# Two products of a seven-product scheme take turns matmul by matmul, and the order after them moves

## The diff under test

A11 and A12 are issued in one loop, a matmul of each in turn, after the waits of both. Behind them, in a slot with values, the order changes from S3, S2, values, S1, values, attend, S4, A22 to S3, values, S2, values, S1, attend, S4, A22. Slots without values keep their order apart from the turns. ScalarE's, VectorE's and GpSimd's programs are as before.

```diff
-            def product(r, e):
+            def product_bank(r, e):
...
+                return bank
+
+            def products(r, *es):
+
+                group, j = r // PAIRS, r % PAIRS
+                banks = [product_bank(r, e) for e in es]
                 for kk in range(2):
                     for i, (w, xs) in enumerate(((wqk_hi, x_hi), (wqk_hi, x_lo), (wqk_lo, x_hi))):
-                        last = nc.tensor.matmul(bank, w[:, e, kk, P * j:P * (j + 1)], xs[:, e, kk, :],
-                                                start=(e in (A11, A12, S3) and kk == 0 and i == 0),
-                                                stop=(kk == 1 and i == 2), skip_group_check=True)
-                last.then_inc({A12: side_ready, S3: diff_ready, A22: diff_ready}.get(e, chain_ready), 1)
+                        for e, bank in zip(es, banks):
+                            last = nc.tensor.matmul(bank, w[:, e, kk, P * j:P * (j + 1)], xs[:, e, kk, :],
+                                                    start=(e in (A11, A12, S3) and kk == 0 and i == 0),
+                                                    stop=(kk == 1 and i == 2), skip_group_check=True)
+                            if kk == 1 and i == 2:
+                                last.then_inc({A12: side_ready, S3: diff_ready, A22: diff_ready}.get(e, chain_ready), 1)
...
-                    for e in (A11, A12):
-                        product(r, e)
+                    products(r, A11, A12)
 
                     pe.wait_ge(probsT_saved, pair)
-                    for e in (S3, S2):
-                        product(r, e)
+                    products(r, S3)
                     if within:
                         values(group + within[0], 0)
+                        products(r, S2)
+                        values(group + within[0], 1)
                         if (k, p) == MIX_SLOT:
 
                             pe.wait_ge(side_done, chained(r) + 1)
                             mix_bias(1, acc[:, 3, :])
-                        product(r, S1)
-                        values(group + within[0], 1)
+                        products(r, S1)
                         attend(pair - 1, k)
                     else:
+                        products(r, S2)
                         attend(pair - 1, k)
-                        product(r, S1)
-                    product(r, S4)
-                    product(r, A22)
+                        products(r, S1)
+                    products(r, S4)
+                    products(r, A22)
```

## The program it belongs to

```python
qkv = (x @ Wqkv + bqkv).reshape(b, n, 3, h, dh)          # h = 16, dh = 32
scores = where(mask, einsum('bhnd,bhmd->bhnm', q, k) * scale, min)
y = einsum('bhnm,bhmd->bhnd', softmax(scores), v)
x = layernorm(x + (y @ Wproj + bproj))                   # twice, layer 0 and layer 1
```

## The kernel as it stood

| what | value |
|---|---|
| time, median of 3 | 1778.04 us |
| the profiled execution's own time | 1775.51 us |
| its span | 1773.7 us |
| TensorE busy | 1753.1 us (99%) |
| VectorE busy | 1470.9 us (83%) |
| ScalarE busy | 894.6 us (50%) |
| GpSimd busy | 807.7 us (46%) |
| granted TensorE clock | 0.999 |
| TensorE's waits for ScalarE's saves of the chain bank (L917) | 3.1 us in 4 waits |
| TensorE's waits for ScalarE's save of the transposed probabilities (L936) | 5.1 us in 5 waits |
| starts of 256-column matmuls, within a product | 1339.06, 1339.18 us |
| starts of the next one, the first of another bank | 1339.29 us |

### Profiler output for the unedited kernel

The page is one execution under the profiler, slowest core; times in us unless marked ns, Lnnn a source line. Parts: engine busy times, 40 slices in busy tenths (PEclk is TensorE's granted clock), DMA queues, the critical chain, the costliest instruction groups (busy, mean ns, idle before and its releaser), DMA issues.

```text
span 1773.7 us, 58702 instructions
## 1 busy us (share of the span) xinstructions
PE 1753.1 (99%) x25664; PEld 1501.9 (85%) x25664; DVE 1470.9 (83%) x1973; ACT 894.6 (50%) x1689; POOL 807.7 (46%) x768
## 2 busy tenths in 40 slices
PE   9999999999999999999999999999999999999997
PEld 8788888888888888888878888888888888888885
DVE  5688988888888888888868988888888888888887
ACT  5455544555544555545545555555455554455543
POOL 1455544445544455543325544554344554445511
PEclk9999999999999999999999999999999999999999
DMA  9123222222212222123333122221222212222111
GB/s 219 45 61 91 61 62 67 67 68 61 52 52 68 61 70 60 42 61 97 97 73 90 56 67 68 61 63 41 68 61 73 61 41 63 69 62 64 46 44 43
DMA packets 124525, 118.64 MB, mean 67 GB/s; under 512 B 8816, under 2 KB 88688, under 8 KB 124272
## 3 DMA queue, kind: packets, MB, share of 16 engines
q1 hardware_dynamic: 123632, 113.85, 26.0%
q10 hardware_dynamic: 640, 1.05, 0.3%
HBM read 81.31 MB, written 33.55 MB: 65 GB/s over the span
## 4 chain that ended last, share of the span: by engine, by line
PE 98%; DVE 1%; ACT 1%; issue 0%; POOL 0%; POOLq 0%; DVEq 0%
PE acc L566 33%; PE acc L622 19%; PE acc L714 14%; PE acc L670 7%; PE acc L719 7%; PE att L654 6%; PE att L690 5%; PE acc L595 5%; PE acc L731 1%; PE att L622 1%; ACT probsT L936 0%; PE acc L690 0%; DVE wqk_lo L1067 0%; ACT v_rows L931 0%; DVE row_max L1110 0%
## 5 line engine op out<-in xcount | busy, mean ns | idle before, releaser
L566 PE MATMUL acc<-x_hi,wqk_hi 128*128 128x256 f32 x1568 | 462.3, 295 | 3.1 <-ACT partial L917 3.1
L566 PE MATMUL acc<-x_hi,wqk_lo 128*128 128x256 f32 x1568 | 441.8, 282 | 0.0
L566 PE MATMUL acc<-x_lo,wqk_hi 128*128 128x256 f32 x1568 | 441.7, 282 | 0.0
L1305 POOL TENSOR_TENSOR var_eps<-mean_var,epsilon 128x1 f32<-128x1 f32 x128 | 25.4, 199 | 832.7 <-DVE mean_var L1144 832.7
L936 ACT ACTIVATE probsT<-acc 128x1024 f32<-128x1024 f32 x128 | 131.7, 1029 | 363.9 <-PE acc L670 363.8
L566 PEld LDWEIGHTS acc<-x_hi,wqk_hi 128*128 128x128 f32 x1568 | 295.4, 188 | 19.2 <-issue 2.5
L566 PEld LDWEIGHTS acc<-x_lo,wqk_hi 128*128 128x128 f32 x1568 | 296.3, 189 | 4.9 <-issue 0.2
L566 PEld LDWEIGHTS acc<-x_hi,wqk_lo 128*128 128x128 f32 x1568 | 294.5, 188 | 0.0
L917 ACT ACTIVATE partial<-acc,bias_qkv 128x256 f32<-128x256 f32 x336 | 157.8, 470 | 171.2 <-PE acc L566 171.2
L1112 DVE TENSOR_TENSOR probs<-probs,row_max 128x1024 f32<-128x1024 f32 x128 | 203.9, 1593 | 4.4
L714 PE MATMUL acc<-wvp_hi,yT_hi 128*128 128x512 f32 x512 | 203.6, 398 | 1.7 <-issue 1.1
(11 more groups left out here) (102 smaller groups left out, 3358.6 us busy)
## 6 DMA issues: line engine op xcount, KB each, us to landing
x_res<-in_x SPq DMA_DIRECT2D x64, 256.0 KB, 2.8
hidden<-x_res SPq DMA_DIRECT2D x64, 256.0 KB, 2.1
x_in<-hidden SPq DMA_DIRECT2D x64, 256.0 KB, 4.9
x_res<-hidden SPq DMA_DIRECT2D x64, 256.0 KB, 2.7
out<-x_res SPq DMA_DIRECT2D x64, 256.0 KB, 2.1
x_in<-in_x SPq DMA_DIRECT2D x60, 256.0 KB, 5.2
w_raw<-in_L_gnn_Wqkv SPq DMA_DIRECT2D x96, 64.0 KB, 2.0
w_raw<-in_L_gnn_Wqkv SPq DMA_DIRECT2D x16, 128.0 KB, 6.6
```

The costliest lines, as they stand in the source:

```text
L566: last = nc.tensor.matmul(bank, w[:, e, kk, P * j:P * (j + 1)], xs[:, e, kk, :], start=(e in (A11, A12, S3) and kk == 0 and i == 0), stop= ...
```

## A guess before measuring

TensorE, busy 99% of the span, was taken to bound the kernel with unchanged work. 1778 us plus 17 us of waits before S4 gave 1795 us, range 1785 to 1805; the added 0 to 4 us is not in that sum.

## On the chip

The kernel now needs 1.6% more time.

The changed kernel takes 1803.73 us (median, 1803.49 to 1803.93), against 1777.71 us of the kernel before in the same comparison. The medians lie 26.0 us apart, but single executions of the kernel before ran from 1775.23 to 1780.49 us. The ratio, estimated from the single executions, is 1.0161, with a 95% interval of 1.0149 to 1.0174: 1.6% slower, or 28.6 us on 1777.71 us. The profiled execution took 1803.76 us and its span is 1802.0 us, 28.3 us longer than before; the granted TensorE clock is 0.999 in both.

A forecast was written before the change was run, and what follows sets the result against it.

The forecast's parts named there:

- alternating the banks changes nothing: TensorE's matmuls of 256 columns start 0.12 us apart within a product and equally across a change of bank: no effect.
- The wait before S4: Last slot of a group: ScalarE's save of S1 ends 1.38 us later; TensorE waits 0.64 us, 26 times, 17 us.
- The other 86 slots: No blocks rounded there; about 0.2 us left between S1's save and S4; 0 to 4 us added for this thin margin.
- The step that failed: VectorE's later sums start about 1.4 us later; waits of 0.4 to 0.6 us and more absorb part; results wanted later.

## Review

### Why the prediction was wrong in size and right in its way

The main cause, outright: in 26 slots, the last of a group, the new order makes TensorE wait twice, 0.62 us before the product S4 and 0.50 us before the next slot's scores. TensorE was busy for 99% of the span, and nothing later made up for the waits: 26 x 1.12 = 29 us. The first wait comes from ScalarE, which saves S1 late because the late S2 starts its chain of work late. The second comes from VectorE, whose normalising of the probabilities now starts just behind a split on GpSimd (the low part of a block of x) instead of ahead of it and takes 2.12 us instead of 1.21 us. The time went from 1777.71 to 1803.73 us (ratio 1.0161). The prediction was 1795 us: it had the first wait and missed the second.

- **That alternating the banks changes nothing** was right. With A11 and A12 in sequence again and the new order kept the kernel took 1803.08 us, ratio 1.0160 to the kernel before, against 1.0161 with the turns. The starts of matmuls read across a change of bank in the trace before (0.11 us, and 0.12 us within a product) had said so.
- **The wait before S4** was right in mechanism and size. The prediction moved ScalarE's gapless chain from the save of S2 to the save of S1 by half a values step, and got 0.64 us for each of 26 slots, 17 us. The trace shows 0.62 us in 26 slots, 16 us. Letting ScalarE round two of the three blocks after the save of S1 took this wait away, and the kernel took 1775.67 us, ratio 1.0002 (the other wait went with it, as VectorE then starts earlier too and GpSimd's work has moved). Holding up only GpSimd, which leaves this wait, left 1789.63 us, ratio 1.0084, or 15 us.
- **The other 86 slots** were given 0 to 4 us for a thin margin, which the sum of 1795 us then left out. They lost nothing: from slot to slot all slots but the 26 are together 0.8 us shorter than before.
- **The step that failed** is the one on VectorE: that its later sums, about 1.4 us later, would be absorbed by its waits, with its results "wanted later still". The prediction says this of the other 86 slots, where it held, and for the 26 it adds no term for VectorE at all. There the sum behind the save of S1 begins 1.39 us later in the slot. TensorE itself is 0.62 us late by then, so 0.77 us of that count against the 1.31 us that VectorE had to spare before the scores. About 0.5 us would have been left: with GpSimd's later splits held until the normalising was done, that was measured, 0.52 us, and the wait was gone. But an instruction's length depended on what it ran against. The normalising of the probabilities (two inputs in on-chip memory) used to start 0.52 us ahead of a GpSimd split and took 1.21 us. Moved later, it starts 0.26 us behind that split and takes 2.12 us. Those 0.9 us are more than was left, and TensorE waits 0.50 us, 13 us in all. The trace before had shown the price in the same slot: the subtraction of the row maximum, 0.27 us behind another split, took 2.10 us.
- **The late S2 is not needed for this second wait.** With S2 back in its old place, and only S1 later, right ahead of attend, the wait before the scores stayed whole (11.6 us in 26, 1790.09 us, ratio 1.0086). With S2 back and GpSimd held the kernel took 1775.01 us, ratio 0.9998.
- **That 1803.73 us lies just inside the stated 1785 to 1805 us** is luck. Beside the first wait its only allowance was 0 to 4 us for the other slots; nothing in it stood for a second wait in the 26.

The Trainium skill states this contention: by "SBUF — State Buffer", section "Who interferes with whom", a VectorE instruction with two inputs in SBUF and a GpSimd instruction that reads SBUF exclude each other through a shared port, and "Issue order, not op shape, decides who blocks". By that rule the traces here agree: 1.21 and 1.84 us with VectorE first, 1.29 and 2.12 us with GpSimd first. The port itself is not seen in any trace here, only that the later one loses about the time that the first has left.

What stays open is small: no run has the save of S1 on time with the splits held exactly where the changed kernel has them. Two kernels come near. In both the normalising begins 9.54 us after the slot's first product, 0.76 us earlier than in the changed kernel. With S2 back it starts 0.12 us behind a split, takes 2.26 us, and the scores wait 0.45 us. With the two blocks rounded later it takes 1.82 us, and the scores do not wait. So the earlier start alone was not enough; the shorter overlap was needed too.

### What to carry to other kernels

When an order changes on a bound engine, follow each result that moves through the in-order queues of the other engines to the next place where the bound engine takes one. Do it for the slot where those queues are fullest, not for the average one. And where VectorE and GpSimd both work on on-chip memory, don't carry a duration over to a new start: look who starts first there, and price the overlap anew. Here the one behind took 0.9 us more, and a margin of 1.31 us became a wait.

### What the runs showed of the hardware

- VectorE's normalising of 128x1024 and GpSimd's split of 128x512 in their overlap behave as if one excluded the other: alone 1.21 and 1.29 us; with VectorE 0.52 us ahead, 1.21 and 1.84 us; with GpSimd 0.26 us ahead, 2.12 and 1.29 us; with GpSimd 0.12 us ahead, 2.26 and 1.30 us. In these three the one behind loses what the first still had to run, less 0.12 to 0.14 us.
- Matmuls of 256 columns that alternate between two banks go at the pace of those that stay in one: 12 of them took 1.51 us (1304.53 to 1306.04, in the changed kernel), and 12 in sequence the same 1.51 us (1338.50 to 1340.01, before).
